# Dividing the copies of transposed probabilities between VectorE and ScalarE by head, in two attention stages

**Trace summary.** The page is one execution under the profiler, slowest core; times in us unless marked ns, Lnnn a source line. Parts: engine busy times, 40 slices in busy tenths (PEclk is TensorE's granted clock), DMA queues, the critical chain, the costliest instruction groups (busy, mean ns, idle before and its releaser), DMA issues. The chain is left out here.

```text
span 3741.0 us, 83949 instructions
## 1 busy us (share of the span) xinstructions
PE 3129.3 (84%) x24330; PEld 2507.5 (67%) x24331; DVE 2462.3 (66%) x9422; ACT 2169.3 (58%) x4611; POOL 760.6 (20%) x937
## 2 busy tenths in 40 slices
PE   7999999995676599978888988869999854999990
PEld 5666666665555488866666666658888742888880
DVE  5666676668788544428888888856766558444446
ACT  6777777775422455538888888845454534444440
POOL 0000000004200311101111111103222215555550
PEclk9999999995699799989999999979999755999995
DMA  1000000001244322227767776730000122222228
GB/s 46 23 18 23 23 18 23 23 1 54 102 146 143 122 91 90 62 68 226 220 217 222 228 224 216 222 109 12 24 17 23 57 80 81 74 73 73 73 69 295
DMA packets 284247, 365.85 MB, mean 98 GB/s; under 512 B 23200, under 2 KB 244000, under 8 KB 283680
## 3 DMA queue, kind: packets, MB, share of 16 engines
q1 hardware_dynamic: 256272, 301.32, 25.1%
q0 software_dynamic: 19200, 52.45, 4.5%
q10 hardware_dynamic: 8592, 10.09, 0.8%
HBM read 277.14 MB, written 86.64 MB: 97 GB/s over the span
## 5 line engine op out<-in xcount | busy, mean ns | idle before, releaser
L611 ACT ACTIVATE att_probs<-att_probs,att_negmax 128x256 f32<-128x256 f32 (+1 forms) x2048 | 834.3, 473 | 130.5 <-DVE att_negmax L767 130.0
L542 PE MATMUL att_probsT_ps<-ident,att_probs 128*128 128x128 f32 x3584 | 562.3, 284 | 114.6 <-ACT att_probs L611 114.3
L542 PEld LDWEIGHTS att_probsT_ps<-ident,att_probs 128*128 128x128 f32 x3584 | 394.9, 142 | 320.4 <-issue 213.3
L1914 DVE TENSOR_TENSOR ffn_hT_low<-ffn_h,ffn_hT_high 128x512 fp32r<-128x512 f32 x256 | 204.5, 799 | 356.0 <-ACT ffn_hT_high L1821 356.0
L767 DVE CUSTOM_DVE_ANT_0 att_probs<-att_scores,att_bias 128x256 f32<-128x256 f32 x1024 | 376.4, 419 | 7.8 <-issue 3.9
L778 DVE COPY att_probsT<-att_probsT_ps 128x384 f32<-128x384 f32 (+1 forms) x512 | 317.7, 621 | 87.7 <-PE att_probsT_ps L542 84.8
L619 ACT ACTIVATE att_probsT<-att_probsT_ps 128x384 f32<-128x384 f32 (+1 forms) x512 | 276.8, 541 | 165.9 <-PE att_probsT_ps L542 163.8
L1816 ACT ACTIVATE ffn_h<-ffn_h_ps,ffn_b 128x512 f32<-128x512 f32 x256 | 176.0, 688 | 337.2 <-PE ffn_h_ps L1746 337.1
L767 DVE CUSTOM_DVE_ANT_0 att_probs<-att_scores,att_mask 128x128 f32<-128x128 f32 (+1 forms) x1024 | 316.7, 353 | 27.2 <-issue 27.1
L1757 PE MATMUL ffn_o_ps<-ffn_w_high,ffn_hT_high 128*128 128x256 f32 x1024 | 295.9, 289 | 39.8 <-DVE ffn_r L1988 26.8
L1757 PE MATMUL ffn_o_ps<-ffn_w_low,ffn_hT_high 128*128 128x256 f32 x1024 | 290.1, 283 | 0.0
(11 more groups left out here) (282 smaller groups left out, 7170.6 us busy)
## 6 DMA issues: line engine op xcount, KB each, us to landing
att_bias<-in_fside_Bx16xSxS SPq DMA_DIRECT2D x512, 256.0 KB, 3.3
v_kept<-balanced_v SPq DMA_DIRECT2D x32, 512.0 KB, 2.9
ffn_raw_w<-in_L_ffn_w SPq DMA_DIRECT2D x16, 1024.0 KB, 6.9
att_v<-v_kept SPq DMA_DIRECT2D x32, 512.0 KB, 5.9
combine_row<-rows_out SPq DMA_DIRECT2D x32, 512.0 KB, 10.9
att_ctx<-in_ctx SPq DMA_DIRECT2D x32, 256.0 KB, 2.9
x_res<-in_x SPq DMA_DIRECT2D x32, 256.0 KB, 3.2
rows_in<-L0rows_z SPq DMA_DIRECT2D x32, 256.0 KB, 2.1
```

The source lines that it names most:

```text
L542: last = pe.transpose(p_t[h % 2][:, to:to + P], probs[:, h % RING, at:at + P], sh.ident[:])
L611: last = act.activation(out, out, ACT.Exp, bias=negmax[:, h % RING, t:t + 1], scale=-1.0)
L1914: dve.tensor_tensor(hT["low"][:, f % HRING, :], h[:, f % 2, :], hT["high"][:, f % HRING, :].bitcast(F32), ALU.subtract).then_inc(h_low, 1)
```

**Starting point.**

| | before |
|---|---|
| median time (3 runs) | 3739.94 us (3735.97 to 3741.31) |
| the profiled execution: time, span | 3742.72 us, 3741.0 us |
| busy: PE / VectorE / ScalarE | 3129.3 / 2462.3 / 2169.3 us |
| mean granted TensorE clock | 0.910 |
| copies of probabilities, VectorE (L778) | x512, 317.7 us |
| copies of probabilities, ScalarE (L619) | x512, 276.8 us |

**Reference program.**

```python
def attention(x, ctx, Wq, Wk, Wv, Wo, bias):          # bias: causal mask, or the input
    q, k, v = heads(LN(x) @ Wq.T), heads(ctx @ Wk.T), heads(ctx @ Wv.T)
    p = softmax(q @ k.T / sqrt(16) + bias)             # 32 x 16 x 256 x 256
    return x + join_heads(p @ v) @ Wo.T

x = attention(x, ctx, ..., causal)
x = x + balanced_experts(LN(x))
x = attention(x, ctx, ..., bias)
x = x + gelu_ffn(LN(x)); x = LN(x); x = x + top2_experts(x)
```

**Patch.** The sets of heads that VectorE copies are other ones: six instead of eight in the first stage, seven instead of eight in the second. VectorE also copies one transposed input, `cT` in the first stage and `yT` in the second, which ScalarE copied. In the first stage `aggregate` moves from step 2 to 1 and `cT` from 0 to 1; in the second `normalise` moves from step 2 to 3. In the first stage ScalarE copies `outT` behind the jobs of a step instead of ahead of them.

```diff
-    AT = dict(moments=0, cT=0, aggregate=2, normalise=3, yT=3, q=5, back0=7, k=8, back1=10, heads=11, out=12, v=14)
+    AT = dict(moments=0, aggregate=1, cT=1, normalise=3, yT=3, q=5, back0=7, k=8, back1=10, heads=11, out=12, v=14)
     if kept:
-        AT = dict(moments=0, aggregate=1, normalise=2, yT=3, q=5, back0=7, back1=9, heads=11, out=13)
+        AT = dict(moments=0, aggregate=1, normalise=3, yT=3, q=5, back0=7, back1=9, heads=11, out=13)
...
-    ON_DVE = [h for h in range(H) if h % 2 == (1 if kept else 0)]
+    ON_DVE = [1, 2, 4, 6, 9, 11, 14] if kept else [1, 2, 3, 4, 6, 8]
+    IN_ON_DVE = "yT" if kept else "cT"
...
                 if not kept:
-                    copy_cT(-1)
-                copy_yT(-1)
+                    copy_yT(-1)
...
-                        if h % QUAD == 0 and (unit := group_at(b, h - 1, first)):
+                        if kept and h % QUAD == 0 and (unit := group_at(b, h - 1, first)):
                             copy_outT(*unit)
                         for job in awaiting(h, first, last):
-                            if job == "yT":
+                            if job == "yT" and not kept:
                                 copy_yT(b)
-                            elif job == "cT":
-                                copy_cT(b)
...
+                        if not kept and h % QUAD == 0 and (unit := group_at(b, h - 1, first)):
+                            copy_outT(*unit)
...
+                def copy_in(b):
+
+                    filled(dve, IN_ON_DVE, b)
+                    dve.tensor_copy((yT if kept else cT)[:], two_of()).then_inc(bank_read, 1)
...
                 aggregate()
+                if not kept:
+                    copy_in(-1)
                 normalise(-1)
+                if kept:
+                    copy_in(-1)
...
                         for job in awaiting(h, first, last):
-                            if job in ("back0", "back1"):
+                            if job == IN_ON_DVE:
+                                copy_in(b)
+                            elif job in ("back0", "back1"):
```

More of the change, by code:

```diff
@@ L623, in copy_yT @@
                     act.activation(yT[:], two_of(), ACT.Copy).then_inc(bank_read, 1)
-                def copy_cT(b):
-                    filled(act, "cT", b)
-                    act.activation(cT[:], two_of(), ACT.Copy).then_inc(bank_read, 1)
                 def copy_k(b, par):
```

**Estimate beforehand.** The prediction took TensorE, busiest in both attention stages, to be bound in a ring with VectorE's work between quads' scores. Its sum was 3740 - 13 - 16 = 3711 us; it predicted 3713 us, range 3683 to 3748.

**Outcome.** About level: a run takes 0.43% more time than it did.

The changed kernel took 3756.6 us (median of 6 runs, 3755.0 to 3758.82); the kernel before, run beside it, 3740.62 us (3735.97 to 3744.67). The ratio is 1.0043, 95% interval 1.003 to 1.0056: slower by 16 us. The profiled execution has a span of 3753.3 us, against 3741.0 us.

A forecast was written before the change was run, and what follows sets the result against it.

The forecast's parts named there:

- 13 us less from the causal stage: Causal stage, first quad: two VectorE copies out, one larger in; 0.41 us a batch, about 13 us in 32 batches.
- 16 us less from the bias stage: Bias stage: head 13's copy leaves VectorE for ScalarE; 0.5 of its 0.69 us a batch allowed, 16 us in 32 batches.
- the work between two scores: Both attention stages: what counts is VectorE's work between one quad's scores and the next's, tightest in the first quad.
- The way to slower that the prediction named: Causal stage: ScalarE's exponentials and copies follow one another while TensorE waits; 0.8 us a batch, 26 us; slower 0.20.

**Why the prediction was wrong.**

The prediction was 3713 us, from 3740 us: 13 us less from the causal stage, 16 us less from the bias stage, by taking copies of probabilities out of what VectorE does between the scores of the first quad (four heads) of a batch and those of the next. Measured were 3756.6 us against 3740.62, a ratio of 1.0043 (1.003 to 1.0056).

**The main cause of the outcome** is where VectorE's loop of the bias stage came to lie in its program. The change leaves 12 instructions fewer ahead of it. With 12 idle memsets put in ahead of that stage's loop, and nothing else changed, the changed kernel took 3673.6 instead of 3756.6 us: the place of the loop cost 83 us (87.5 us in the stage itself, from first to last row maxima). The kernel before took 3706.63 us with 80 such memsets ahead of its causal loop and 48 ahead of its bias loop; with 36 instead of 48, which gives its bias loop the place that the changed kernel's has, it took 3800.88 us, 94.3 us more, with every head, job and copy as it was. In the bad place VectorE stands twice at each of the 14 turns of the loop, for about 1.9 us each, 54.6 us in all, and waits for nothing that the profile shows; instructions are read by DMA in every iteration (61 packets in 650 us, 3 in the good place). That the pauses are waits for these reads is argued from their coming and going together. The remaining 33 of the stage's 87.5 us stand behind the pauses: at the turn that was looked at TensorE is idle for 4.8 us, and afterwards is granted 0.59 of its clock over 7 us, mostly the lower level of 1.2 GHz; over the stage the mean fell from 1.00 to 0.94. How the 33 us divide was not measured.

By the Trainium skill, "Runtime: NRT & Kernel Launch", section "Instruction fetch mechanics", an engine's instruction memory is a small first-in first-out window, read ahead in sequence, and a taken branch to a target outside the window has to wait for a read. The traces agree in kind: pauses at turns alone, and packets in every iteration only where there are pauses. The same section gives two 16 KiB blocks (256 instructions each) as the window. Here the packets were of 8 KB, and the bias loop came out as if blocks of 128 decide: the changed kernel's paused as it was and moved by 70, not by 12 or 36, and that of the kernel before paused moved by 116, not by 128 or as it was. No place of the block ends lets two blocks of 256 give that pattern, so here the measurement decides.

**The step that failed** is the one that took the work between two scores to be all that the change alters, so that the whole difference was -29 us. It left out the place of the instructions, which cost 83 us. By stages, from first to last maxima, with the two kernels without pauses (the kernel before with 80 and 48 memsets, the changed one with 12) between the kernel before and the changed one:

| | causal stage | bias stage |
|---|---|---|
| new division of the work, both without pauses | 776.8 to 756.6: -20.2 us | 790.2 to 769.5: -20.7 us |
| pauses that the kernel before had, and the change took away | 806.3 to 776.8: -29.5 us | none |
| pauses that the change brought | none | 769.5 to 857.0: +87.5 us |

That makes +17.1 us, where the medians say +16.0. The causal stage of the changed kernel is 755.2 us without the 12 memsets and 756.6 us with them, though its code is the same, so a stage is known to a microsecond or two. The kernel before had pauses of the same kind in its causal loop, 14 of about 2.8 us, and they stood in its list of waits as 38.9 us of "issue" in front of the moments, in the same first quad that the prediction argued from. The prediction had no term for that row, and did not ask why the bias loop had none. That was the missed warning: a pause that one of two like loops has and the other has not is one that a change of the code can move.

**What was right.** With neither kernel pausing, the new division was 33.0 us faster (3706.63 to 3673.6 us), where 29 us had been forecast. The nearness is in part luck: the two stages together gained 40.9 us, more than the 13 and 16 us by a good third, and some 7 us of it were lost outside them. What lies outside the two stages took 2139 to 2147 us in the seven profiles (2141 in the changed kernel as it is, 2147 with the 12 memsets), so the loss does not go with the new division alone; no run gives a reason for it. The quad whose timing the argument used shortened about as stated. In the causal stage it was to lose 0.41 us a batch, two copies less and one larger copy more. The scores of the first and of the second quad in the kernel before with its loops moved, then in the changed one with its bias loop moved:

```profile
319.14 0.94 PE L527 MATMUL att_scores<-att_kT,att_q_half 32*128 32x128 f32 x16
...
324.64 0.94 PE L527 MATMUL att_scores<-att_kT,att_q_half 32*128 32x128 f32 x16
```

```profile
315.51 0.94 PE L528 MATMUL att_scores<-att_kT,att_q_half 32*128 32x128 f32 x16
...
320.55 0.94 PE L528 MATMUL att_scores<-att_kT,att_q_half 32*128 32x128 f32 x16
```

5.50 us became 5.04, 0.46 less. In the bias stage 0.5 us a batch was allowed. There the kernel before took 6.44 us between the two, and the changed one with its loop moved 5.88 us, 0.56 less:

```profile
2003.85 1.15 PE L526 MATMUL att_scores<-att_kT,att_q_half 32*128 32x256 f32 x16 [0.27 <-DVE att_negmax L767]
...
2010.29 1.15 PE L526 MATMUL att_scores<-att_kT,att_q_half 32*128 32x256 f32 x16
```

```profile
1993.69 1.15 PE L528 MATMUL att_scores<-att_kT,att_q_half 32*128 32x256 f32 x16 [0.27 <-DVE att_negmax L769]
...
1996.96 0.65 PE L544 MATMUL att_probsT_ps<-ident,att_probs 128*128 128x128 f32 x4 [1.03 <-ACT att_probs L613]
...
1999.57 1.15 PE L528 MATMUL att_scores<-att_kT,att_q_half 32*128 32x256 f32 x16
```

TensorE's wait for the first exponential of the quad fell from 1.61 to 1.03 us. Both stages gained somewhat more than the first quads explain, 20.2 us against 32 times 0.46 = 14.7, and 20.7 us against 32 times 0.56 = 17.9. Where the rest comes from was not tested, nor which of the moved heads and jobs bring the gain; that copies out of the first quad bring most of it is argued from these rows, not shown by a run of its own.

**The other side.** The way to slower that the prediction named, ScalarE copying heads 9 to 15 in a row while TensorE waits for a bank, did not come about: the causal stage is the one that got faster, and TensorE is 97% busy there. Slower came by a way that was not on the list.

**What to carry to other kernels.**

A loop of some hundred instructions on one engine can have a cost that depends on where it lies, as both attention loops of VectorE had here: before a small change to such a kernel is judged, look for "issue" pauses once per turn and for packets of the instruction queue in the loop's stretch, in the kernel before and in the one after. If one has them and the other has not, compare the two with the loops moved by a few idle instructions, or what is measured is the place and not the change; here it hid a gain of 33 us behind a loss of 16. A pause at a turn is not priced by its length: 54.6 us of pauses cost the bias stage 87.5 us, and 38.9 us cost the causal stage 29.5 us.

**What the runs showed of the hardware that was not expected.**

- A loop of 342 VectorE instructions, well under four blocks of 128 (512), ran the bias stage in 857.0 us as the change left it, 769.5 us moved by 12 instructions, 769.3 us by 36 and 821.5 us by 70. That is as if it paused when it touches a fourth block of 128, with the block ends where the double pause puts them; the causal loop does not fit the same block ends. About five packets of 8 KB an iteration went with the pauses. One more than the four touched fits a read-ahead that pushes out the first block just before the jump back to it; that is argued from the counts, and no run shows it.
- The pause is not of one length: 2.0 us on the mean and 2.3 us at most where there was one a turn in the changed kernel (bias loop moved by 70), 2.8 and 3.0 us in the causal loop of the kernel before, up to 3.2 us in its bias loop when moved.
- Pauses of VectorE do not cost what they last. In the causal stage 38.9 us of them cost 29.5 us; at the turn looked at, TensorE still had scores and transposes to do in the 2.75 us. In the bias stage 54.6 us cost 87.5 us; there TensorE stood 4.8 us at the turn looked at and was granted 0.59 of its clock behind it.
